# A GRU and its expert layer: two stages of split products made one stage of plain fp32 products, tile by tile

**Profile.** One profiled execution on the slowest core, in us unless ns is written; L12 is line 12 of the kernel. 1 busy time (PEld: TensorE's weight loads), 2 busy tenths in 40 slices (PEclk: granted clock), 3 DMA queues, 4 the chain that ended last, 5 costly groups with the idle time before them and its releaser, 6 DMA issues. The chain is left out here.

```text
span 893.9 us, 19835 instructions
## 1 busy us (share of the span) xinstructions
PE 675.6 (76%) x7808; PEld 510.5 (57%) x7808; DVE 501.7 (56%) x968; ACT 405.7 (45%) x804; POOL 305.2 (34%) x406
## 2 busy tenths in 40 slices
PE   4998799999998355999777755041994377766996
PEld 2656677777776255788676621041783246654785
DVE  4567788788666345453174349820331165455796
ACT  2667577768775225333183415210441013321784
POOL 5998248779400000431014426524003300003033
PEclk9999999999999668899989988555997585556999
DMA  5620250610000000200000044003011100003251
GB/s 196 157 90 1 63 175 2 141 48 2 1 1 1 28 7 4 96 0 1 1 8 3 0 135 151 0 15 99 14 36 44 51 1 0 0 1 118 115 212 47
DMA packets 25711, 46.19 MB, mean 52 GB/s; under 512 B 4432, under 2 KB 15696, under 8 KB 23984
## 3 DMA queue, kind: packets, MB, share of 16 engines
q1 hardware_dynamic: 24624, 43.22, 15.6%
q0 software_dynamic: 1024, 2.10, 0.8%
HBM read 40.06 MB, written 5.25 MB: 51 GB/s over the span
## 5 line engine op out<-in xcount | busy, mean ns | idle before, releaser
L541 DVE TENSOR_TENSOR front_hlo<-front_a,front_hhi 128x512 fp32r<-128x512 f32 x144 | 113.7, 790 | 53.4 <-ACT front_hhi L448 51.9
L441 ACT ACTIVATE front_a<-front_up,front_b 128x512 f32<-128x512 f32 x144 | 98.9, 687 | 34.4 <-PE front_up L296 26.0
L448 ACT CAST front_hhi<-front_a 128x512 fp32r<-128x512 f32 x144 | 88.0, 611 | 0.0
L294 PE MATMUL front_y<-front_hhi,front_whi 128*128 128x512 f32 x144 | 58.8, 408 | 10.9 <-DVE front_hlo L541 10.9
L294 PE MATMUL front_up<-front_thi,front_whi 128*128 128x512 f32 x144 | 63.0, 438 | 2.2 <-DVE front_tlo L496 2.2
L295 PE MATMUL front_up<-front_tlo,front_whi 128*128 128x512 f32 x144 | 57.7, 401 | 0.0
L296 PE MATMUL front_up<-front_thi,front_wlo 128*128 128x512 f32 x144 | 57.7, 400 | 0.0
L296 PE MATMUL front_y<-front_hhi,front_wlo 128*128 128x512 f32 x144 | 57.0, 396 | 0.0
L295 PE MATMUL front_y<-front_hlo,front_whi 128*128 128x512 f32 x144 | 56.9, 395 | 0.0
L975 POOL TENSOR_TENSOR down_hs<-kron_H,zero 128x512 f32<-128x512 f32 x16 | 21.1, 1323 | 81.6 <-SPq L62 56.6
L867 POOL TENSOR_TENSOR tables_space<-kron_rows,kron_cst 128x512 f32<-128x512 f32 x16 | 20.3, 1275 | 60.8 <-PE up_px L884 30.8
(11 more groups left out here) (340 smaller groups left out, 1784.9 us busy)
## 6 DMA issues: line engine op xcount, KB each, us to landing
front_gate<-gate_rows SPq DMA_DIRECT2D x8, 1024.0 KB, 15.1
e_gate<-gate_rows SPq DMA_DIRECT2D x8, 1024.0 KB, 5.8
front_raw<-in_e_w SPq DMA_DIRECT2D x9, 512.0 KB, 4.3
sorted_w<-in_e_wp SPq DMA_DIRECT2D x8, 544.0 KB, 8.0
front_raw<-in_k_tab SPq DMA_DIRECT2D x4, 1024.0 KB, 4.9
kdn_wdown<-in_k_wdown SPq DMA_DIRECT2D x1, 2048.0 KB, 9.0
by_slot<-sorted_empty SPq DMA_DIRECT2D x1, 1472.0 KB, 14.2
from_slot<-e_yT SPq DMA_DIRECT2D x5, 256.0 KB, 2.3
```

The lines of the kernel that those rows point to most:

```text
L294: nc.tensor.matmul(out, left[0], right[0], start=start, stop=False)
L441: nc.scalar.activation(a[:, u % 3, :], up[:, u % 3, :], ACT.Gelu_apprx_tanh, bias=b1[:, u % UNITS:u % UNITS + 1]).then_inc(s_act, 1)
L448: nc.scalar.copy(hhi[:, u % 3, :], a[:, u % 3, :]).then_inc(s_hi, 1)
L541: tt(hlo[:, u % 3, :], a[:, u % 3, :], hhi[:, u % 3, :].bitcast(F32), ALU.subtract).then_inc(s_lo, 1)
```

**Starting point.**

| engine | busy us | share of the span |
| --- | --- | --- |
| PE | 675.6 | 76% |
| DVE | 501.7 | 56% |
| ACT | 405.7 | 45% |
| POOL | 305.2 | 34% |

**Computes.**

```python
# recurrence: the video input is the same at every step
vz = video @ C_z + b_z;  vr = video @ C_r + b_r;  vh = video @ C + b
xz = x @ W_z;  xr = x @ W_r;  xh = x @ W
for t in range(32):
    z = sigmoid(xz[t] + h @ U_z + vz)
    r = sigmoid(xr[t] + h @ U_r + vr)
    hh = tanh(xh[t] + (r * h) @ U + vh)
    h = (1 - z) * h + z * hh
# experts, for every token h[t]
shared = (silu(h @ sw1) * (h @ sw3)) @ sw2          # 256 hidden
s = sigmoid(h @ router_w.T)                          # 8 experts
idx = top_2(s + router_bias);  gate = s[idx] / sum(s[idx])
routed = sum(gate[e] * (gelu(h @ ew1[e]) @ ew2[e]) for e in idx)   # 128 hidden
x = x + shared + routed
```

**Patch.**

`gru`, `router` and `experts` are replaced by one stage, `back`. The weights of layer 3 are loaded while layer 2's experts run, and GpSimd scales the recurrent ones there, so that each sigmoid can be written as a tanh. In `back` the gather comes back tile by tile; the input products and the video part are accumulated into PSUM by TensorE two steps at a time, in between the recurrent products. Both gates are one tanh of 128 columns. The first twelve steps run without expert work (`ALONE`), with the gathered rows of the later tiles turned in steps 2, 4 and 6. After that come 48 slots, twelve to a tile; a slot holds one up product and, for ten of twelve, one down product, and the remaining twenty steps are dealt out at two steps for three slots. Routing is done per tile, for the first three tiles inside steps 8 to 10, 16 to 18 and 24 to 26. Every expert product is one fp32 product; nothing is split. The diff, cut:

```diff
-def sorted_glu(nc, x, h, d, S, w, s_w, cst, rw, s_cst, by_slot, from_slot):
+def sorted_glu(nc, h, d, S, w, s_w, cst, rw, s_cst, by_slot, from_slot, yT, pos, s_stored, W, fetch):
...
+            for dst, key in fetch[0]:
+                sp.dma_start(dst, d[key]).then_inc(s_gru, 16)
+            sp.dma_start(W["ew"][:, 0:6 * P], d["e3_sw"]).then_inc(s_e3, 16)
+            sp.dma_start(W["ew"][:, 6 * P:].rearrange("p (e c) -> p e c", e=8), d["e3_wp"].rearrange("e p c -> p e c")).then_inc(s_e3, 16)
...
-            pool.wait_ge(s_stored, 16 * len(SETS))
-            for g in range(G):
-                nc.gpsimd.indirect_dma_start(back[:, g, :], None, from_slot, bass.IndirectOffsetOnAxis(pos[:, g:g + 1], 0)
-                                             ).then_inc(s_back[g // 4], 16)
...
-            for k in range(NT):
-                pe.wait_ge(s_back[k], 16 * 4)
-                for g in range(4 * k, 4 * k + 4):
-                    last = nc.tensor.transpose(glu[:, k // 2, k % 2, g % 4 * P:(g % 4 + 1) * P], back[:, g, :], S["ident"][:])
-                last.then_inc(s_turn, 1)
...
-def gru(nc, x, h, d, S):
-def router(m, tag, tokens, d, S, gates_dram, mode, EG, logits, gT, rows, s_w, loads):
-def experts(nc, tag, tokens, resid, result, d, S, gates_dram, *, route, E, chunks, kind, act_fn, wcols,
-            shared=None, bufs=2, out_view=lambda a: a, out=None):
...
+KINDS = ("g0", "u0", "g1", "u1") + tuple(range(8))
+PER_TILE = len(KINDS)
+SLOTS = NT * PER_TILE
+ALONE = 12
+def event(s, half):
+    p = 2 * s + half
+    if not 0 <= s or p % 3 == 2:
+        return None, None
+    i = p - p // 3
+    t = ALONE + i // 2
+    return (t, i % 2) if t < T else (None, None)
+def back(nc, x, h, d, S, out, W, pos, from_slot, s_stored, stored, gates_dram):
...
+        @block.gpsimd
+        def _(pool):
+            pool.wait_ge(s_stored, stored)
+            for g in range(G):
+                nc.gpsimd.indirect_dma_start(rows[:, g, :], None, from_slot, bass.IndirectOffsetOnAxis(pos[:, g:g + 1], 0)
+                                             ).then_inc(s_rows[g // 4], 16)
+            def turn_rows(k):
+                pe.wait_ge(s_rows[k], 16 * 4)
+                if k == 0:
+                    pe.wait_ge(s_vid, 1)
+                else:
+                    pe.wait_ge(s_x, k)
+                for g in range(4):
+                    last = nc.tensor.transpose(misc[:, g * P:(g + 1) * P], rows[:, 4 * k + g, :], S["ident"][:])
+                last.then_inc(s_rowT, 1)
+            def input_video(pair):
+                for g in range(3):
+                    nc.tensor.matmul(rec[:, pair % 2, 2 * g * N:2 * (g + 1) * N], S["ident"][:],
+                                     vid[:, g, :, :].rearrange("p s n -> p (s n)"), start=g == 0, stop=False, skip_group_check=True)
+            def input_x(pair):
+                pe.wait_ge(s_x, 2 * pair // STEPS + 1)
+                for g in range(3):
+                    nc.tensor.matmul(rec[:, pair % 2, 2 * g * N:2 * (g + 1) * N], GW[:, g, :],
+                                     x[:, 2 * pair:2 * pair + 2, :].rearrange("p t n -> p (t n)"), start=False, stop=False,
+                                     skip_group_check=True)
+            def recurrent(t, g, right):
+                for n in range(2):
+                    half = slice(n * H2, (n + 1) * H2)
+                    last = nc.tensor.matmul(rec[half, t // 2 % 2, at(t, g)], U[:, g, half], right, start=False, stop=True,
+                                            skip_group_check=True)
+                return last
+            def gru_gates(t):
+                pe.wait_ge(s_h, t + 1)
+                recurrent(t, 1, state(t))
+                recurrent(t, 0, state(t)).then_inc(s_pre, 1)
+                pair = t // 2 + 1
+                if 2 * pair < T:
+                    if t % 2 == 0:
+                        input_video(pair)
+                    else:
+                        input_x(pair)
+                if t % STEPS == 0 and t > 0:
+                    logits(t // STEPS - 1)
+                if t % STEPS == 2 and t > STEPS:
+                    turn_gates(t // STEPS - 1)
+            def gru_candidate(t):
+                pe.wait_ge(s_rh, t + 1)
+                recurrent(t, 2, rh[:]).then_inc(s_pre, 1)
...
+            def up_step(w):
+                k, i = w // PER_TILE, w % PER_TILE
+                col = (0, 2 * P, P, 3 * P)[i] if i < 4 else 6 * P + (i - 4) * 2 * P
+                if i == 0:
+                    pe.wait_ge(s_tok, k + 1)
+                if w >= 3:
+                    pe.wait_ge(s_mul, w - 2)
+                nc.tensor.matmul(up[:, w % 3, :], EW[:, col:col + P], tok[:, k % 2, :], start=True, stop=True).then_inc(s_up, 1)
+            def down_step(w):
+                k, i = w // PER_TILE, w % PER_TILE
+                if i in (0, 2):
+                    return
+                col = 4 * P + (i // 2) * P if i < 4 else 6 * P + (i - 4) * 2 * P + P
+                pe.wait_ge(s_mul, w + 1)
+                if i == 1 and k >= 2:
+                    pe.wait_ge(s_take, k - 1)
+                nc.tensor.matmul(y[:, k % 2, :], EW[:, col:col + P], hb[:, w % 3, :], start=i == 1, stop=i == PER_TILE - 1
+                                 ).then_inc(s_down, 1)
...
+            turn_rows(0)
+            input_video(0)
+            input_x(0)
+            for t in range(ALONE):
+                gru_gates(t)
+                if t in (2, 4, 6):
+                    turn_rows(t // 2)
+                gru_candidate(t)
+            for w in range(2):
+                up_step(w)
+            for s in range(SLOTS):
+                if s == 30:
+                    logits(NT - 1)
+                if s == 32:
+                    turn_gates(NT - 1)
+                gru(event(s, 0))
+                if s + 2 < SLOTS:
+                    up_step(s + 2)
+                gru(event(s, 1))
+                down_step(s)
...
+            def gru_gates(t):
+                act.wait_ge(s_pre, 2 * t + 1)
+                nc.scalar.activation(zr[:], rec[:, t // 2 % 2, 0:4 * N].rearrange("p (g s n) -> p g s n", g=2, s=2)[:, :, t % 2, :],
+                                     ACT.Tanh).then_inc(s_zr, 1)
+                if t % STEPS == 0 and t > 0:
+                    route_sigmoid(t // STEPS - 1)
+                if t % STEPS == 2 and t > STEPS:
+                    copy_turned(t // STEPS - 1)
+            def gru_candidate(t):
+                act.wait_ge(s_pre, 2 * t + 2)
+                nc.scalar.activation(hh[:], rec[:, t // 2 % 2, at(t, 2)], ACT.Tanh).then_inc(s_hh, 1)
...
+            def route_sigmoid(k):
+                act.wait_ge(s_logit, k + 1)
+                nc.scalar.activation(v["value"][:].rearrange("p g e -> p (g e)"), misc[:, 0:32], ACT.Tanh, scale=0.25).then_inc(s_sig, 1)
...
+            def act_step(w):
+                i = w % PER_TILE
+                if i in (1, 3):
+                    return
+                act.wait_ge(s_up, w + 1)
+                if w >= 3:
+                    act.wait_ge(s_mul, w - 1 if kind(w - 3) in ("g0", "g1") else w - 2)
+                if i < 4:
+                    nc.scalar.activation(a[:, w % 3, :], up[:, w % 3, :], ACT.Tanh, scale=0.5).then_inc(s_act, 1)
+                else:
+                    nc.scalar.activation(a[:, w % 3, :], up[:, w % 3, :], ACT.Gelu).then_inc(s_act, 1)
+            for t in range(ALONE):
+                gru_gates(t)
+                gru_candidate(t)
+            for s in range(-1, SLOTS - 1):
+                if s == 30:
+                    route_sigmoid(NT - 1)
+                if s == 32:
+                    copy_turned(NT - 1)
+                gru(event(s, 0))
+                act_step(s + 1)
+                gru(event(s, 1))
...
+            def gru_gates(t):
+                dve.wait_ge(s_zr, t + 1)
+                stt(rh[:], zr[:, 1, :], 1.0, state(t), ALU.add, ALU.mult).then_inc(s_rh, 1)
+                stt(q[:], zr[:, 0, :], -1.0, state(t), ALU.add, ALU.mult).then_inc(s_own, 1)
+                if t % STEPS == 0 and t > 0:
+                    route_first(t // STEPS - 1)
+                if t % STEPS == 1 and t > STEPS:
+                    route_weights(t // STEPS - 1)
+            def gru_candidate(t):
+                dve.wait_ge(s_hh, t + 1)
+                stt(p_[:], zr[:, 0, :], 1.0, hh[:], ALU.add, ALU.mult).then_inc(s_own, 1)
+                dve.wait_ge(s_own, 2 * t + 2)
+                stt(h[:, t, :], q[:], -0.5, p_[:], ALU.mult, ALU.add).then_inc(s_h, 1)
+                if t % STEPS == 0 and t > 0:
+                    route_second(t // STEPS - 1)
+                if t % STEPS == 1 and t > STEPS:
+                    route_gates(t // STEPS - 1)
+                if t % STEPS == 2 and t > STEPS:
+                    tokens(t // STEPS - 1)
...
+            def add_rows(k):
+                dve.wait_ge(s_rowT, k + 1)
+                tt(x_tile(k), x_tile(k), misc[:], ALU.add).then_inc(s_x, 1)
...
+            def mul(w):
```

(237 more changed lines are left out.)

383 lines of the change are left out of this document (12 added, 371 removed).

**Forecast.** The prediction took the wait chain to bound the old recurrence and TensorE the experts, now overlapped. It summed 692 + 38 + 10 + 86 + 33 + 5 = 864 us of span, about 865 us of time, range 846 to 885 us.

**Outcome.** Change in run time: -4.6%.

The changed kernel took 853.81 us (median of four runs, 852.53 to 857.0) against 895.37 us for the kernel before in the same series: a ratio of 0.9543, with a 95% interval from 0.9511 to 0.9576, or some 42 us less. Its profiled execution took 852.55 us, with a span of 850.5 us.

What follows compares the result with a forecast made beforehand.

Steps and rivals of the forecast that it cites:

- The start: Beginning of layer 3's recurrence after the hand-over: expected at 692 us in the sum of the span.
- the steps alone: First twelve recurrence steps without expert work: 38 us, plus 10 us for turning rows and routing the first tile.
- the slots with steps: Thirty slots mixing expert products with the other twenty steps: 86 us.
- the end: Last eighteen slots, 33 us, then the last tile's routing, eviction and store, 5 us.
- The recurrence begins near 692 us: Hand-over to layer 3: later tiles, weight load and input table fall away, so recurrence starts near 692 instead of 724.6 us.
- Twelve steps alone at a clock of 0.50, 38 us, and 10 us for turning and routing: Steps before the slots: 3.2 us each at half clock, 38 us; turning rows and routing the first tile add 10 us.
- forecast of 3.2 us a step: Each step run alone: the old kernel's 2.42 us at clock 0.50 plus two additions, 3.2 us.
- 0.35 and 0.4 us: Additions to each step alone: waiting for both gates 0.35 us, wider input products ahead of the candidate 0.4 us.
- Thirty slots at an 85% busy share, 86 us: Slots with recurrence: 47 us of expert products and 26 us of steps' products, 73 us of TensorE, make 86 us.
- Eighteen slots and the end, 38 us: Last slots: 33 products, 28 us, or 33 us at the busy share; last tile's routing, eviction and store 5 us.
- TensorE stays at 0.50 and the kernel takes 925 us: Rival for the thirty slots: half clock turns 73 into 146 us, kernel about 925 us; slower was given 0.05.
- The experts before were bound by TensorE with three fp32r products for each product: Old layer 3's expert stretch: TensorE bounds it, with three fp32r products per product; no separate gain was given.

**Why the prediction was right, and where its steps missed.**

The main cause of the 42 us is the overlap of the recurrence with the expert products, and it pays in two ways of about the same size, by TensorE's clock and by hidden waits. With all 32 steps ahead of the expert work, plain products and early hand-over unchanged, the kernel took 895.4 us, as much as before the change (893.1 us in that series). With the same order and a product that nobody reads in each step it took 867.7 us: the granted clock in the steps rose from 0.50 to 0.95 and a step fell from 3.53 to 2.42 us. Of these 28 us, 7 lie in the first twelve steps, which the changed kernel runs alone as well: from the first tile of x to step 11 it is 43.9 us with all steps ahead, 36.9 us with the added products and 42.8 us in the changed kernel. From step 12 to the end of the span it is 159.0, 137.7 and 118.4 us. So of the 40 us that the overlap is worth there, 21 come with the clock, and 19 are left for hiding the steps' waits behind other products; that second share is a difference and wasn't run by itself. The forecast named the overlap as its mechanism, and that was right; the full clock stood in it only as something that could be lost, and not as half of what the overlap gives.

- *The forecast of 865 us, from 846 to 885 us.* The kernel took 853.8 us, inside the range and 11 us below its middle. The sum of the span was 864 us, and 850.5 us were measured. The start, the steps alone, the slots with steps and the end were put 1.7, 6.0, 3.3 and 2.5 us too high.
- *The recurrence begins near 692 us.* The first gate product started at 691.6 us, and its input products at 690.3 us. The early start is on the path: with all four tiles turned and added ahead of step 0 the kernel took 872.8 us. But it is no saving by itself, and its worth can't be added to that of the overlap. The run with the steps ahead had the early start too, and its stretch from the first tile of x to the first up product took 118.0 us against 77.8 us for the recurrence before.
- *Twelve steps alone at a clock of 0.50, 38 us, and 10 us for turning and routing.* They took 42.0 us in place of 48. The failed step is the clock: it was 0.83 on the mean up to 716 us, where a step without a turn took 2.42 us at a clock of 0.98 or more, and 0.50 after that, where a step without routing took 3.54 us. The forecast of 3.2 us a step lay between the two and fitted neither. It added 0.35 and 0.4 us, which no row gave, to a step of the old kernel at 0.50; the runs show 1.1 us (3.53 against 2.42), of which the input products are 0.87 (3.53 against 2.66 us for a step without them). Turning and routing lengthened the steps by some 7 us in place of 10.
- *Thirty slots at an 85% busy share, 86 us.* They took 82.7 us. That the size held is luck: two errors nearly cancelled. The work was larger than the 73 us reckoned, since a plain product takes about 0.96 us beside the small ones and not 0.86: 54 us for 56 of them, 27 us for the steps' own and 2 us for the routing of two tiles, which the sum left out. And the busy share was 99.6%. The 85% is a mean over the first 400 us and takes in stages without a recurrence between expert products; where there was one from end to end, TensorE was busy for 95% of the time. The windows of the kernel before (stretch, length, busy PE, PEld, DVE, ACT, POOL, granted clock, DMA share, GB/s):

```profile
100.00:300.00 200.00, 190.76 (x1199) 145.95 (x1197) 147.62 (x281) 142.46 (x270) 92.11 (x147) 1.00 0.18 48
300.00:400.00 100.00, 68.84 (x1916) 59.10 (x1917) 48.36 (x81) 35.98 (x47) 18.68 (x21) 0.78 0.09 30
```

  The products of that stretch are split ones, whose records are 0.40 us long and start 0.23 us apart. The Trainium skill, Perfetto Trace Analysis, section Identifying the Most-Contended Engine, says that matmul busy share is no good measure of how close TensorE is to its roofline, because matmuls are pipelined; these rows agree in that the records overlap.
- *Eighteen slots and the end, 38 us.* They took 35.5 us.
- *TensorE stays at 0.50 and the kernel takes 925 us.* It did not happen: the clock was 1.00 in the slots, with expert products in every gap (TensorE busy for 82.34 of 82.7 us). The mechanism was the right one to fear, as the 28 us from the added products show, but it bites where the steps run alone.
- *The experts before were bound by TensorE with three fp32r products for each product.* Three fp32r products took 0.68 us there, and between 844 and 857 us they followed each other without a gap. The forecast named no gain from the plain form, and there is none for TensorE: a plain product takes 0.86 us. Made plain in the old kernel alone they cost 0.98% (0.67% to 1.29%). With the splits put back in the new stage the kernel took 856.2 us, a difference that the intervals don't resolve. So the plain form is no source of the gain that these runs can see; it trades 0.18 us of TensorE for 1.3 us of VectorE and ScalarE per hidden tile (the split's 0.68 and 0.61 us). The Trainium skill, FP8 and Floating Point Precision, section TensorE Precision Notes, states that true fp32 is four passes through the array. The trace comes near it: 0.86 us is 3.7 times the 0.23 us from one fp32r product to the next.

**What to carry to other kernels.**

Price a step that is bound by its chain of waits at the granted clock that it will run at, and ask what moving work into it does at 0.50: here the step went from 2.42 to 3.53 us. Laying dense products between such steps pays twice, by the clock and by hidden waits (21 and 19 us here). Before calling the removal of a split a relief, measure the spacing of the products from start to start, not their recorded lengths.

**What was not expected of the hardware.**

More work made a kernel faster. With all 32 steps ahead of the expert work, thirty-two products of 384 columns whose result is not used shortened it from 895.4 to 867.7 us: in the steps TensorE was then busy for 58.5 of 64 us at a granted clock of 0.95, against 67.4 of 92 us at 0.50 without them. 0.50 and 1.00 are the two levels, 1.2 and 2.4 GHz. The Trainium skill, TensorE: Matmul & The Clock Gate, section Part 1, says that half clock is the default state and that activity releases it; the two runs agree. The operations of the chain on VectorE and ScalarE take as long at either clock (the tanh of both gates 0.28 us, r * h 0.23 us). It was for the most part the input products, 1.58 us at 0.50 against 0.77 us at 1.00, that stood between r * h and the candidate product.
